# Deferring GpSimd's constant fills behind VectorE's first tiles and masks, with the first unit's rows written by ScalarE

**Trace summary.** How to read it: one execution, slowest core, us unless ns; L and a number is a source line. 1 busy time by engine, 2 the same in 40 slices (tenths; PEclk the granted TensorE clock), 3 DMA queues, 4 the chain that set the end, 5 groups by cost and what they waited for, 6 DMA issues and landing times.

```text
span 119.5 us, 2427 instructions
## 1 busy us (share of the span) xinstructions
PE 108.4 (91%) x838; PEld 88.2 (74%) x838; DVE 80.3 (67%) x264; ACT 74.1 (62%) x160; POOL 36.7 (31%) x47
## 2 busy tenths in 40 slices
PE   6649568997899999999999999999999999999992
PEld 2225245655567666776769999999899999999991
DVE  6683998989946779424895876977967555552221
ACT  2323719874889958858598857575545665566540
POOL 5664999905903134004024423802000000000000
PEclk9985999999999999999999999999999999999999
DMA  2799900146050024050000000000000100000001
GB/s 75 207 322 367 348 28 0 16 18 178 0 150 28 3 53 130 1 174 4 0 5 0 0 5 0 3 0 0 0 5 3 44 0 5 0 0 0 0 5 44
DMA packets 8457, 6.64 MB, mean 56 GB/s; under 512 B 644, under 2 KB 6878, under 8 KB 8446
## 3 DMA queue, kind: packets, MB, share of 16 engines
q1 hardware_dynamic: 7310, 5.89, 15.2%
q0 software_dynamic: 192, 0.14, 1.8%
q10 hardware_dynamic: 944, 0.46, 1.3%
HBM read 6.20 MB, written 0.26 MB: 54 GB/s over the span
## 4 chain that ended last, share of the span: by engine, by line
PE 75%; DVE 16%; DMA 3%; ACT 1%; POOL 1%; issue 1%; DVEq 0%; ACTq 0%; POOLq 0%
PE bank L590 22%; PE bank L576 7%; PE bank L577 6%; PE bank L578 6%; PE bank L503 6%; PE bank L485 5%; DVE junk L915 5%; PE bank L488 5%; PE bank L448 5%; DMA x_sb<-in_x_dram 3%; DVE maskb L904 2%; PE bank L402 2%; DVE xn L864 2%; PE bank L712 2%; PE bank L425 1%
## 5 line engine op out<-in xcount | busy, mean ns | idle before, releaser
L824 ACT ACTIVATE PT<-bank,cols 128x256 f32<-128x256 f32 x64 | 30.0, 475 | 19.0 <-PE bank L578 19.0
L590 PE MATMUL bank<-w_sb,PT 128*128 128x128 f32 x240 | 36.5, 275 | 0.0
L590 PEld LDWEIGHTS bank<-w_sb,PT 128*128 128x128 f32 x240 | 31.8, 190 | 0.0
L915 DVE CUSTOM_DVE_ANT_0 junk<-bank,maskb 128x512 bf16<-128x512 f32 x32 | 21.6, 696 | 4.8 <-PE bank L448 4.7
L576 PE MATMUL bank<-xe_part,w_part 128*128 128x256 f32 x64 | 23.3, 364 | 0.0
L775 ACT ACTIVATE PT<-bank 128x512 f32<-128x512 f32 x32 | 18.1, 596 | 5.7 <-PE bank L488 5.1
L1034 DVE SCALAR_TENSOR_TENSOR acc<-bank,wexp,acc 128x128 f32<-128x128 f32 x32 | 9.8, 346 | 14.8 <-PE bank L590 14.0
L488 PE MATMUL bank<-QA,KA 96*128 96x256 f32 x64 | 18.2, 377 | 0.0
L577 PE MATMUL bank<-xe_part,w_part 128*128 128x256 f32 x64 | 18.0, 282 | 0.0
L578 PE MATMUL bank<-xe_part,w_part 128*128 128x256 f32 x64 | 18.0, 281 | 0.0
L328 POOL TENSOR_TENSOR w_part<-w_sb,w_part 128x512 fp32r<-128x512 f32 x8 | 10.3, 1290 | 20.4 <-ACT w_part L783 20.3
(11 more groups left out here) (146 smaller groups left out, 149.1 us busy)
## 6 DMA issues: line engine op xcount, KB each, us to landing
w_sb<-in_L_ffn_W_dram SPq DMA_DIRECT2D x16, 256.0 KB, 5.4
adj_sb<-in_adj_dram SPq DMA_DIRECT2D x2, 512.0 KB, 7.5
hn_sb<-in_L_gnn_h_neigh_dram ACTq DMA_DIRECT2D x1, 256.0 KB, 4.1
x_sb<-in_x_dram SPq DMA_DIRECT2D x1, 128.0 KB, 3.4
x_sb<-in_x_dram ACTq DMA_DIRECT2D x1, 128.0 KB, 6.5
out_dram<-acc SPq DMA_DIRECT2D x1, 128.0 KB, 1.8
out_dram<-acc SPq DMA_DIRECT2D x2, 64.0 KB, 1.5
w_sb<-in_L_gnn_Wq_dram ACTq DMA_DIRECT2D x1, 64.0 KB, 4.0
```

The costliest lines, as they stand in the source:

```text
L590: last = pe.matmul(bank[S_BANK[m % 2]][:, t * P:(t + 1) * P], hid[:, n % NH_RING, t * P:(t + 1) * P], w2_sb[:, e, c, :], start=(c == 0 and ...
L824: act.activation(hid[:, n % NH_RING, :], bank[X_BANK[(NU * NX_U + n) % len(X_BANK)]][:, 0:TOK], ACT.Gelu, bias=cols[:, C_B1 + n % HALF_E:C ...
L915: dve.tensor_tensor_reduce(out=junk[:, n % 2, :], in0=bank[S_BANK[n % 2]][:], in1=maskb[:, unit[u][0] * HT + t, :], scale=1.0, scalar=-3e3 ...
```

**Starting point.**

| what | value |
|---|---|
| time, median of 3 runs | 121.2 us (120.64 to 122.14) |
| profiled execution: time / span | 121.43 us / 119.5 us |
| busy share PE, DVE, ACT, POOL | 91%, 67%, 62%, 31% |
| chain that ended last: PE, DVE, DMA | 75%, 16%, 3% |
| granted PE clock, slices of 3 us from 0 to 15 us | 9, 9, 8, 5, 9 tenths |

**Reference program.**

```python
x = x + gnn(layernorm(x), h_neigh, adj, ...)     # msg = h_neigh + E[1] where an edge is
#   q = h@Wq.T+bq;  k = msg@Wk.T+bk;  v = msg@Wv.T+bv     (8 heads of 16)
#   scores = q.k/4, where(adj == 0) -> -1e9;  softmax;  @v;  @Wo.T+bo
x = x + ffn(layernorm(x), ...)
#   weights = renormalised top 2 of softmax(x@Wr+br)
#   h = gelu((xn*ln_g[e]+ln_b[e])@W1[e]+b1[e]);  y = h@W2[e]+b2[e];  out = sum of two y
```

**Patch.** POOL builds identb right after the first constants. It computes the first half's reciprocal deviations, waits for the first normalised tiles (`xn1_ready` 1), and only then fills the constant rows of heads 4 to 7. It computes the second half's deviations, waits for the second normalised tiles (which DVE writes after the masks), and then fills Va and the second half's query rows. The constant rows of heads 0 to 3, which POOL filled first, are written by ACT in three activations that read a tile of zeros, two ahead of its first work on E and one after msgT. PE waits for these three ahead of the first score, and the counts of `const_ready` follow.

```diff
             def first_rstd(half):
-                pool.wait_ge(const_ready, rest[0])
                 pool.wait_ge(var1_ready, half + 1)
...
-            rest_rows(QA[MAXROW:KROWS, 0:G, 0:TOK], 0.0)
-            first_rstd(0)
-            rest_rows(KA[MAXROW:KROWS, 0:G, :], 1.0)
-            first_rstd(1)
             step(pool.memset(identb[:], 0.0))
             pool.affine_select(out=identb[:], in_=identb[:], ...).then_inc(ident_ready, 1)
             pool.wait_ge(ident_ready, 2)
+            first_rstd(0)
+            pool.wait_ge(xn1_ready, 1)
             rest_rows(QA[MAXROW:KROWS, G:H, 0:TOK], 0.0)
             rest_rows(KA[MAXROW:KROWS, G:H, :], 1.0)
-            pool.wait_ge(const_ready, rest[0])
+            pool.wait_ge(const_ready, 2)
+            first_rstd(1)
+            pool.wait_ge(xn1_ready, 2)
             step(pool.memset(Va[:], 0.0))
             pool.memset(Va[:, :, :, DH:DH + 1], 1.0).then_inc(va_const_ready, 1)
             pool.wait_ge(va_const_ready, 1)
             rest_rows(QA[MAXROW:KROWS, :, TOK:T], 0.0)
-            pool.wait_ge(const_ready, rest[0])
+            pool.wait_ge(const_ready, 3)
...
-            pe.wait_ge(const_ready, 2)
+            pe.wait_ge(first_const_ready, 3)
             for n in range(NS_U):
                 score(n)
...
             act.activation(scrap[:], warm[:, 0:1], ACT.Exp)
+            no_rows = warm[MAXROW:KROWS, :].unsqueeze(1).broadcast_to([KROWS - MAXROW, G, N])
+            act.activation(QA[MAXROW:KROWS, 0:G, 0:TOK], no_rows[:, :, 0:TOK], ACT.Copy).then_inc(first_const_ready, 1)
+            act.activation(KA[MAXROW:KROWS, 0:2, :], no_rows[:, 0:2, :], ACT.Copy, bias=1.0).then_inc(first_const_ready, 1)
             act.wait_ge(early_done, 1)
...
             act.activation(msgT[:], bank[2][:], ACT.Identity, bias=cols[:, C_E1:C_E1 + 1]).then_inc(msgT_ready, 1)
+            act.activation(KA[MAXROW:KROWS, 2:G, :], no_rows[:, 2:G, :], ACT.Copy, bias=1.0).then_inc(first_const_ready, 1)
```

More of the change, by code:

```diff
@@ L178, in gnn_ffn_kernel @@
         dve_step = sem("dve_step")
+        first_const_ready = sem("first_const_ready")
         var1_ready, rstd1_ready, xn1_ready, xn1T_ready = sem("var1_ready"), sem("rstd1_ready"), sem("xn1_ready"), sem("xn1T_ready")
@@ L277, in rest_rows @@
             def rest_rows(dst, value):
-                rest[0] += 1
                 pool.memset(dst.bitcast(F32), value).then_inc(const_ready, 1)
             def first_rstd(half):
-                pool.wait_ge(const_ready, rest[0])
                 pool.wait_ge(var1_ready, half + 1)
@@ L287, in first_rstd @@
                 pool.wait_ge(rstd1_ready, half + 1)
-            rest = [0]
-            rest_rows(QA[MAXROW:KROWS, 0:G, 0:TOK], 0.0)
-            first_rstd(0)
-            rest_rows(KA[MAXROW:KROWS, 0:G, :], 1.0)
-            first_rstd(1)
             step(pool.memset(identb[:], 0.0))
@@ L438, in score @@
                 if n == NS_U:
-                    pe.wait_ge(const_ready, 4)
+                    pe.wait_ge(const_ready, 2)
                 if n == NG * NS_U:
-                    pe.wait_ge(const_ready, 5)
+                    pe.wait_ge(const_ready, 3)
                 if t % HT == 0:
```

**Estimate beforehand.** One serial path up to the first score was taken to bound the kernel there; 1.3 us for tiles and 1.5 for masks make 2.8, perhaps 3.3 with overlap, so 121.2 - 3.0 = 118.2 us, range 116.9 to 119.7.

**Effect.** Run time went down by 3.0%.

The changed kernel takes 117.72 us (median of 4 runs, 117.15 to 117.76) against 121.04 us for the kernel before, measured beside it (4 runs): ratio 0.970, 95% interval 0.966 to 0.975. The span of the profiled execution falls from 119.5 to 115.9 us.

What follows compares the result with a forecast made beforehand.

Steps and rivals of the forecast that it cites:

- That the fills stretch DVE's passes: Ahead of the first score, POOL's fills were taken to stretch DVE's normalised tiles (1.98 us) and masks (2.87 us).
- The term of 1.3 us for the tiles: DVE's pair of normalised tiles beside POOL's KA fill: 1.98 us would fall to at most 0.69, giving back 1.3 us.
- The term of 1.5 us for the masks: DVE's two masks beside POOL's KA and Va fills: 2.87 us would fall to about 1.4, giving back 1.5 us.
- the sum of 3.0 us: Whole gain ahead of the first score, taken off 121.2 us; tiles and masks give 2.8 us, perhaps 3.3 with overlap.
- the allowance for overlapping pairs: On DVE's tiles and masks: the gain of 2.8 us could be perhaps 3.3 us where the pairs overlap.
- That the shift would reach the end: Behind the first score, maxima, scores and experts follow in fixed order, so the earlier start should reach the kernel's end.
- POOL's later fills would start about when they did: On POOL after the deferred fills: starts about unchanged, so Va and the late masks are not late.
- ACT's fills cost nothing visible: ACT's first two fills, about 1 us each, go into a 1.97 us idle gap; the third runs behind msgT.
- The strongest way to the other side: Masks slow by themselves or waiting for adj, only tiles gain: about 120.5 us, up to 121.5; within 2% had 0.27.

**Why the prediction was right, and where a term was off.**

The main cause, as the runs show it: a fill on POOL held DVE's TENSOR_SCALAR passes from SBUF to SBUF until the fill ended, and two such steps stood in series ahead of the first score. In the changed kernel the two normalised tiles take 0.60 us instead of 1.97 and the two masks 0.75 us instead of 2.94. The first score starts 3.40 us earlier (13.11 against 16.51 us), and the time is 3.3 us lower: 117.72 against 121.04 us, ratio 0.970 (0.966 to 0.975).

- **That the fills stretch DVE's passes**, the prediction's first claim, was the right mechanism. With POOL's wait ahead of Va alone taken out, the masks took 2.46 us and the kernel 118.87 us. With the wait ahead of the first fill taken out and the order of two fills swapped, the tiles took 1.97 us beside a fill of 1.80 us, against 1.12 us beside one of 0.94 us, and the kernel 120.02 us against 117.49 us. The hold is only a part of those 2.5 us: PE started on the tiles 0.83 us later (7.87 against 7.04 us), and its own matmuls then ran longer, for a reason left open.
- **The Trainium skill**, "SBUF — State Buffer", section "Who interferes with whom", states that DVE in a two-port mode and GpSimd exclude each other for a whole instruction, and that copies, casts and tensor_scalar can be in that mode. The fills agree: a tensor_scalar pass over 128x2 elements took 0.62 us instead of 0.17 and ended 0.03 us behind a fill. POOL instructions that compute do not: in the changed kernel the tensor_scalar pass over the first maxima took 0.31 us (0.17 us at its shortest in the traces) and ended 1.3 us ahead of the POOL mask beside it, which took 1.9 us. There the measurement decides.
- **The term of 1.3 us for the tiles** was right for DVE (1.37 us less), but only about 1.0 us of it reached PE. PE starts on the tiles 1.32 us earlier, of which 0.3 us is x landing earlier in this execution. DVE was done at 6.42 us instead of 8.11, and PE, busy with other transposes, came at 6.84, so 0.42 us of DVE's gain was not used.
- **The term of 1.5 us for the masks was mis-sized; this is the step that was off.** It took 696 ns, DVE's time for a maximum over 128x512 with one operand in PSUM, for each mask. A mask takes 418 ns, and two overlap to 0.75 us, so the term measured 2.2 us (2.94 less 0.75), and PE's wait for the masks fell by as much (2.45 to 0.22 us). That the sum of 3.0 us came so near the measured 3.3 is in part luck: 0.7 us too little for the masks stood against 0.3 us of the tiles' term that PE could not use, and the allowance for overlapping pairs covered the rest.
- **That the shift would reach the end** was right here. The reason given, that POOL's later fills would start about when they did, was off and too weak: they started 1.5 to 1.9 us earlier, and they must also end before DVE's next small passes. With one wait added to the kernel before, so that only the masks stood alone, the masks took 0.75 us, but the last fill moved to 17.98 us, held the pass over the first maxima for 1.15 us, and the kernel took 121.61 us, no better than before. With all fills deferred and none taken by ACT, the one execution traced, of 120.27 us, had that pass held for 1.39 us. In the changed kernel POOL's last fill ends at 16.04 us, 0.43 us ahead of the pass. Eight kernels were traced, these two among them. From the start of the first score to the end of the span it is 102.4 to 103.1 us in the six whose pass was free of a fill (102.8 in the changed kernel, 103.0 before), and 104.1 and 104.4 us in these two. So an earlier first score reached the end in full where no fill held that pass.
- **Whether ACT's part is needed is not shown.** With all fills deferred and left to POOL, two executions took 115.97 and 117.14 us, as fast as the changed kernel, and two 120.27 and 120.58 us. A deferral without ACT that keeps the last fill clear of the first maxima was not tried.
- **ACT's fills cost nothing visible**, as the prediction had it. They take 1.05 us each (it put about 1 us), and the copy of E's column behind the first two starts at 5.83 us, right as they end; msgT behind it then waits 0.72 us for PE. Behind the third, ACT still waits 1.02 us for PE ahead of the first keys.
- **The strongest way to the other side**, masks that are slow by themselves or wait for adj, did not happen: the masks start at 11.62 us with no wait for a transfer and take 0.75 us. Nor does the granted PE clock explain the gain. From 6 to 9 and from 9 to 12 us it read 0.84 and 0.59 before and 1.00 in the changed kernel, but with the wait ahead of the first fill taken out it read 0.84 and 0.59 again, and that execution took 117.97 us.
- **The two waits are not worth the same.** Without the wait ahead of the first fill the kernel took 117.49 us, no change; without the one ahead of Va, 118.87 us. Without both, the executions took 117.14 to 119.38 us, all below the kernel before (120.42 us at the lowest), so the waits are not the whole of the gain. The shorter fill beside the tiles (0.94 us instead of 1.80), which came with ACT's takeover, is a likely part of the rest; its share was not measured.

**What to carry to other kernels.**

Look for a TENSOR_SCALAR pass of DVE from SBUF to SBUF that is several times longer than the same pass elsewhere, and lay POOL's timeline beside it: when it ends just behind a fill, the fill is its price. Moving the fill moves the hold to whatever DVE does next there, be it a pass over four columns; defer it to a gap of DVE, give it to another engine with a gap, or put the short fill first, and check what the last one meets. Size such a pass by the same operation with the same sources, not by one of the same shape that reads PSUM.

**What was not expected of the hardware.**

- A small pass can lose more than a large one: beside a fill 128x4 elements took 1.39 us and 128x2 took 0.62 us, while a PSUM-to-SBUF copy of 128x256 took its usual 0.42 us and the statistics of two 128x128 tiles in SBUF 0.48 us, against 0.47 us without a fill.
- POOL's computing instruction was milder than its fill. With both waits gone, one mask on DVE took 1585 ns, started within a fill and ended 0.28 us behind it; the next, beside POOL's own mask of 1.9 us, took 819 ns.
- The granted clock did not follow PE's durations in the changed kernel. It shows 1.00 from 3 to 12 us, but the four transposes of h_neigh in that stretch took 435 ns each on average, against 287 ns in the kernel before, and 128x128 transposes of a weight 421 ns against 272.
